# A setup stage reordered: W's transfers first, filler transposes on TensorE, zero points on GpSimd, lora_B's low parts on VectorE

**Profile.** How to read it: one execution, slowest core, us unless ns; L and a number is a source line. 1 busy time by engine, 2 the same in 40 slices (tenths; PEclk the granted TensorE clock), 3 DMA queues, 4 the chain that set the end, 5 groups by cost and what they waited for, 6 DMA issues and landing times.

```text
span 191.5 us, 4014 instructions
## 1 busy us (share of the span) xinstructions
PE 170.5 (89%) x1328; PEld 119.9 (63%) x1328; DVE 127.4 (67%) x309; ACT 73.7 (39%) x166; POOL 69.1 (36%) x97
## 2 busy tenths in 40 slices
PE   2879969998989969979979979989999999899993
PEld 1757633665656747556656755656778868588881
DVE  3689996585684595995477467556764499554951
ACT  0477661545653616543542653463332301022000
POOL 6266983003313507663542733103132832310000
PEclk9999996999999999999999999999999999999999
DMA  4997900497473632766251253414213355524993
GB/s 138 306 278 181 310 27 14 157 266 269 162 245 96 232 105 79 234 200 214 67 165 48 65 168 81 126 55 137 74 55 123 120 162 166 133 98 139 378 345 125
DMA packets 25260, 30.36 MB, mean 159 GB/s; under 512 B 7416, under 2 KB 16504, under 8 KB 25240
## 3 DMA queue, kind: packets, MB, share of 16 engines
q1 hardware_dynamic: 21440, 20.05, 33.0%
q0 software_dynamic: 3328, 9.96, 17.3%
q10 hardware_dynamic: 472, 0.09, 0.2%
HBM read 19.34 MB, written 6.55 MB: 135 GB/s over the span
## 4 chain that ended last, share of the span: by engine, by line
PE 53%; DVE 33%; issue 5%; DMA 4%; ACT 4%; SPq 1%; DVEq 0%; ACTq 0%
PE ps_all L1201 15%; PE ps_all L1150 6%; DVE xT_all L601 5%; DVE c L608 5%; PE ps_all L1052 5%; PE ps_all L1117 4%; DMA x_all<-in_L_cond_base_weight 4%; DVE x_all L601 3%; PE ps_all L1106 3%; PE ps_all L1154 3%; PE ps_all L1033 3%; DVE W L601 2%; DVE f L601 2%; PE ps_all L1345 2%; DVE zall L601 2%
## 5 line engine op out<-in xcount | busy, mean ns | idle before, releaser
L1201 PE MATMUL ps_all<-G,xT_all 128*128 128x512 f32 x192 | 52.5, 404 | 0.0
L1201 PEld LDWEIGHTS ps_all<-G,xT_all 128*128 128x128 f32 x192 | 34.2, 189 | 8.6 <-issue 2.6
L341 POOL DMA_INDIRECT wsel<-in_L_cond_W_sess,idx_w x16 | 16.2, 1014 | 52.1 <-PE ps_all L1106 46.7
L489 ACT ACTIVATE gel<-ps_all,bsess 128x256 f32<-128x256 f32 x64 | 25.1, 475 | 22.1 <-PE ps_all L1106 22.1
L353 POOL DMA_INDIRECT lz<-L_z_dram,idx_l x16 | 15.9, 994 | 28.8 <-PE ps_all L1188 27.2
L601 DVE TENSOR_TENSOR xT_all<-ps_all,xT_all 128x512 fp32r<-128x512 f32 (+2 forms) x37 | 18.8, 509 | 10.0 <-ACT xT_all L423 9.4
L1150 PE MATMUL ps_all<-W,cT 128*128 128x512 f16 x64 | 21.1, 380 | 2.3 <-DVE x_all L601 2.3
L362 POOL DMA_INDIRECT WT<-L_dram,idx_l x16 | 15.3, 957 | 16.2 <-PE ps_all L1205 12.9
L423 ACT ACTIVATE xT_all<-ps_all 128x512 fp32r<-128x512 f32 (+1 forms) x36 | 15.5, 456 | 14.6 <-PE ps_all L1188 6.3
L601 DVE TENSOR_TENSOR f<-f,bias 128x512 f16<-128x512 f16 x16 | 6.8, 424 | 20.8 <-ACT f L423 20.8
L601 DVE TENSOR_TENSOR x_all<-x_all,ps_all 128x512 f32<-128x512 f32 x23 | 14.7, 681 | 8.5 <-PE ps_all L1345 8.3
(11 more groups left out here) (181 smaller groups left out, 275.4 us busy)
## 6 DMA issues: line engine op xcount, KB each, us to landing
out<-x_all SPq DMA_DIRECT2D x16, 256.0 KB, 2.7
x_all<-in_x SPq DMA_DIRECT2D x3, 1024.0 KB, 5.4
az<-AT SPq DMA_DIRECT2D x44, 64.0 KB
L_dram<-xT_all SPq DMA_DIRECT2D x4, 512.0 KB, 3.7
Wbs<-AT SPq DMA_DIRECT2D x20, 64.0 KB
x_all<-in_L_ffn_W SPq DMA_DIRECT2D x2, 512.0 KB, 4.2
x_all<-in_L_cond_base_weight SPq DMA_DIRECT2D x2, 512.0 KB, 7.6
x_all<-in_L_cond_lora_B_w SPq DMA_DIRECT2D x4, 256.0 KB, 7.5
```

The costliest lines, as they stand in the source:

```text
L341: nc.gpsimd.indirect_dma_start(wsel[:, u, :], None, W_sess.rearrange("s c h -> (s c) h"), bass.IndirectOffsetOnAxis(idx_w[:, t:t + 1], 0)) ...
L489: nc.scalar.activation(gel[:, j, :], ps[j][:, 0:TH], ACT.Gelu, bias=bsess[:, BT * t + j:BT * t + j + 1]).then_inc(s_gelu, 1)
L1201: mm(dst, xT_all[:, t, a * KC + j, :], G[:, c, j, :], start=i == 0, stop=False, skip_group_check=True)
```

**Timings so far.**

| | before |
|---|---|
| time, median of 3 | 191.45 us (191.12 to 193.1) |
| profiled execution | 193.21 us, span 191.5 us |
| TensorE busy | 170.5 us (89%) |
| VectorE busy | 127.4 us (67%) |
| ScalarE busy | 73.7 us (39%) |
| GpSimd busy | 69.1 us (36%) |
| chain of waits, by engine | PE 53%, DVE 33%, issue 5%, DMA 4%, ACT 4% |

**Computes.**

```python
def dequantize(qweight, qzeros, scales):
    q = qweight[:, None, :] >> shifts[None, :, None] & 15
    z = qzeros[:, :, None] >> shifts[None, None, :] & 15
    ...
    W = (q - z[:, None, :]) * scales[:, None, :]

# layer 0
h = gelu(einsum('bct,bch->bht', xm, W_sess[session_ids]) + b_sess[session_ids][:, :, None])
c = (einsum('bht,hs->bst', h, W2) + b2[None, :, None]) * tmask[:, None, :]
x = x + (c.astype(f16) @ dequantize(qweight, qzeros, scales) + bias)

# layer 1
y = x @ base_weight.T + base_bias
y = y + (x @ lora_A[adapter_ids].T) @ lora_B[adapter_ids].T
H = y @ W.T + b
z = y @ A
...
weights = top-k-masked softmax of H's first E columns and z @ LiMEs.T, per pair of steps
x = x + H + (z * (weights @ LiMEs)) @ Bmat * scaling
```

**Change tried.** The sync queue opens with W's two transfers and Wb's four quarters; the ids move to ScalarE's queue, W2 and b2 to the sync queue behind x0. GpSimd converts the zero points; VectorE does the lora_B subtractions, two ahead of make_c(0) and two ahead of make_c(1). TensorE transposes the identity into an unused bank ten times ahead of the id product and twice behind it. VectorE makes the id row after four small operations. G_products, b_session, D2, hidden and cond change their order on TensorE.

```diff
@@ sync @@
-            for i, ids in ((0, sess_ids), (3, chan_counts)):
-                sp.dma_start(ids_i[0:1, i, :], row(ids)).then_inc(dma["ids"], 16)
             for i in range(2):
                 sp.dma_start(W_raw[:, 2 * i:2 * i + 2, :],
                              W[2 * i * P:2 * (i + 1) * P, :].rearrange("(m p) o -> p m o", p=P)).then_inc(dma[f"W{i}"], 16)
-            for i in range(2):
-                sp.dma_start(Wb_raw[:, 2 * i:2 * i + 2, :],
-                             Wb.rearrange("(p j) d -> p j d", j=KC)[:, 2 * i:2 * i + 2, :]).then_inc(dma[f"Wb{i}"], 16)
+            for j in range(KC):
+                sp.dma_start(Wb_raw[:, j, :], Wb.rearrange("(p j) d -> p j d", j=KC)[:, j, :]).then_inc(dma[f"Wb{j}"], 16)
...
             load_x("x0", 0, 2)
+            for h in range(2):
+                sp.dma_start(W2s[HID * h:HID * h + HID, :], W2).then_inc(dma["w2"], 16)
+            sp.dma_start(b2col[:, :],
+                         b2.rearrange("(n a) -> n a", a=1).unsqueeze(0).to_broadcast([BT, C, 1])).then_inc(dma["w2"], 16)
@@ gpsimd @@
             for t in range(NW):
                 gather_w(t)
+            pool.wait_ge(s_qz, 1)
+            nc.gpsimd.tensor_copy(zero16.rearrange("p (m e) -> p e m", e=8), qz_nib).then_inc(s_z16, 1)
             mask_w(0)
             band(hmask[:, :, :], [[-C, BT], [0, RK]], C)
             pool.sem_inc(s_hmask, 1)
             mask_w(1)
-            lB_lo(0)
-            lB_lo(1)
-            lB_lo(2)
-            lB_lo(3)
             mask_w(2)
             mask_w(3)
@@ scalar @@
-            for i, ids in ((2, lora_ids), (1, seq_lens)):
+            for i, ids in enumerate((sess_ids, seq_lens, lora_ids, chan_counts)):
                 act.dma_start(ids_i[0:1, i, :], row(ids)).then_inc(dma["ids"], 16)
...
-            for h in range(2):
-                act.dma_start(W2s[HID * h:HID * h + HID, :], W2).then_inc(dma["w2"], 16)
-            act.dma_start(b2col[:, :],
-                          b2.rearrange("(n a) -> n a", a=1).unsqueeze(0).to_broadcast([BT, C, 1])).then_inc(dma["w2"], 16)
...
-            act.wait_ge(s_qz, 1)
-            copy(zero16.rearrange("p (m e) -> p e m", e=8), qz_nib).then_inc(s_z16, 1)
@@ vector @@
-            dve.wait_ge(dma["ids"], 64)
-            nc.vector.tensor_copy(ids_row, ids_i[0:1, :, :].rearrange("p i n -> p (i n)")).then_inc(s_row, 1)
             dve.wait_ge(s_masks, 1)
             nc.vector.tensor_copy(ident16[:, :], ident[:, :]).then_inc(s_const, 1)
...
+            dve.wait_ge(dma["ids"], 64)
+            nc.vector.tensor_copy(ids_row, ids_i[0:1, :, :].rearrange("p i n -> p (i n)")).then_inc(s_row, 1)
...
+            def lB_lo(m):
+                rows = slice(m * P, (m + 1) * P)
+                dve.wait_ge(s_lBhi, m + 1)
+                lo_of(lBs[:, 1, :, rows].rearrange("p j (a r) -> p j a r", r=RK),
+                      lB_raw[m].rearrange("p a j r -> p j a r"),
+                      lBs[:, 0, :, rows].rearrange("p j (a r) -> p j a r", r=RK)).then_inc(s_lBlo, 1)
...
             WT_lo(0)
             Wb_lo(0)
-            dve.wait_ge(s_bsp, 1)
-            nc.vector.tensor_copy(bsess[:, :], bs_psum).then_inc(s_bs, 1)
-            WT_lo(1)
             dve.wait_ge(s_fAp, 1)
...
+            WT_lo(1)
             Wb_lo(1)
             WT_lo(2)
...
             Wb_lo(2)
+            dve.wait_ge(s_bsp, 1)
+            nc.vector.tensor_copy(bsess[:, :], bs_psum).then_inc(s_bs, 1)
             WT_lo(3)
             Wb_lo(3)
+            dve.wait_ge(dma["q"], 16)
+            link(ts_(q_i, q_i, q_shift[:, 0:1], None, ALU.logical_shift_right))
+            dve.wait_ge(s_z16, 1)
+            dve.wait_ge(dma["sc"], 16)
             dve.wait_ge(s_WTlo, KC)
...
-
-            dve.wait_ge(dma["q"], 16)
-            link(ts_(q_i, q_i, q_shift[:, 0:1], None, ALU.logical_shift_right))
-            dve.wait_ge(s_z16, 1)
-            dve.wait_ge(dma["sc"], 16)
             link(unpack(0))
             link(unpack(1))
+            link(unpack(2))
             time_mask(0)
-            link(unpack(2))
+            lB_lo(0)
+            lB_lo(1)
             make_c(0)
             time_mask(1)
...
             A_lo(0)
             A_lo(1)
+            lB_lo(2)
+            lB_lo(3)
             make_c(1)
             time_mask(2)
             z_split()
@@ tensor @@
-            pe.wait_ge(s_const, 1)
+            def keep_busy(n):
+                for i in range(n):
+                    nc.tensor.transpose(ps_f[:, 0:P], ident[:, :], ident[:, :])
+
+            pe.wait_ge(s_const, 2)
+            keep_busy(10)
             pe.wait_ge(s_row, 1)
             mm(ps[4][:, 0:4 * NB], ones2[0:1, :], ids_row, start=True, stop=True).then_inc(s_idp, 1)
-            pe.wait_ge(s_const, 2)
+            keep_busy(2)
...
+            G_products(0)
             b_session()
-            G_products(0)
+            G_products(1)
             D2()
-            G_products(1)
+            G_products(2)
             hidden(0)
-            G_products(2)
+            G_products(3)
             cond(0)
-            G_products(3)
             hidden(1)
```

More of the change, by code:

```diff
@@ L174, in ps_l48 @@
             return ps[2 + (t + 1) % 2][:, TH + P:TH + P + ZW]
-        names_dma = ["ids", "w2", "bsess_in", "W0", "W1", "fA", "li", "q", "qz", "sc", "bias", "lA", "Wb0", "Wb1", "bb",
+        names_dma = ["ids", "w2", "bsess_in", "W0", "W1", "fA", "li", "q", "qz", "sc", "bias", "lA", "Wb0", "Wb1", "Wb2", "Wb3", "bb",
                      "crow_in", "bz_in", "Bm", "lrow", "x0", "x1", "x2", "x3", "x4"] + [f"lB{m}" for m in range(KC)]
@@ L364, in gather_L @@
                     bass.IndirectOffsetOnAxis(idx_l[:, t:t + 1], 0)).then_inc(s_Lr[u], 16)
[L366 to L372, removed]
             pool.wait_ge(s_ids, 1)
@@ L442, in Wb_hi @@
             def Wb_hi(j):
-                act.wait_ge(dma[f"Wb{j // 2}"], 16)
+                act.wait_ge(dma[f"Wb{j}"], 16)
                 copy(Wbs[:, 0, j, :], Wb_raw[:, j, :]).then_inc(s_Wbhi, 1)
```

**Effect.** New time over old: 1.0078, so slower.

The changed kernel takes 193.13 us (median of 20, 192.64 to 195.21); the kernel before took 191.74 us (median of 20, 191.12 to 194.05). The ratio is 1.0078, with a 95% interval of 1.005 to 1.0107: slower by 0.8%.

The account below looks back on a forecast made before the run. VectorE was taken to pace the kernel until about 28 us, TensorE from there on; -1.8 - 1.8 + 0.8 = -2.8 us, less a little swallowed by waits, took 191.45 to 188.9 us, range 187.2 to 191.4.

Parts of the forecast that it names:

- The opening: Kernel start: W issued 0.7 us earlier, Wb's first quarter landing sooner; included in the -1.8 us for z_columns' start.
- the rest of that term: Before z_columns: VectorE net -2.5 us, but make_c(0) hardly before 24.9 us; within the -1.8 us for z_columns' start.
- The clock: z_columns, 30 to 40 us: granted clock 0.87 after TensorE idling; with most idle time gone, full rate throughout, -1.8 us.
- The disturbance by GpSimd: From 18.60 to 24.5 us GpSimd's lora_B subtractions slow four VectorE operations, costing about 3.8 us.
- The delay of z_split: Before the first FFN product: two lora_B subtractions (1.35 us) ahead of make_c(1) and z_split, +0.8 us.
- The other side named: Fillers delay id row and W's transposes 1.3 us, low clock elsewhere, VectorE loses 2.7 us: 193.5 us; over-1%-slower chance 0.08.
- a shift at the front reaches the end: Behind 60 us TensorE is nearly always busy, so the gain should be carried to the end.

**Why the prediction was wrong.**

The main cause of the slowdown is the id row, a 1x256 row of ids that VectorE makes from four small transfers. The change issues all four on ScalarE's queue, the last of them at 1.91 us, while the sync queue asks for 1 MB of W from 0.80 us on. The row is made at 5.74 us and not at 2.61 us, and TensorE, whose program has the id product ahead of W's transposes, starts those at 7.70 us and not at 5.28 us. The kernel before with this one edit took 192.71 us against 191.29 us, 1.42 us more, where the whole change costs 1.39 us (193.13 against 191.74 us); the changed kernel with the ids put back took 191.3 us, the time of the kernel before. "At full clock" below means executions without a stretch at half clock.

- **The opening was counted as a gain; it is a loss.** The prediction put the start of z_columns (the routed part's products) 1.8 us earlier, "and this includes what the opening gives: W issued 0.7 us earlier". This is the step that failed. It took W's issue for what TensorE waits for and did not ask what becomes of the ids once W is ahead of them. z_columns started 0.85 us later (29.89 against 29.04 us). With the ids put back it started at 27.62 us, 1.42 us earlier than before, and make_c(0), the VectorE step that the prediction put at 24.9 us, at 24.78 us, so the rest of that term was about right.
- **The clock was read from one execution.** This step failed too. The prediction took the 0.84 us products of z_columns, and the granted clock of 0.87 from 30 to 40 us, for a property of that stage, caused by TensorE's idle time, and counted 1.8 us for curing it. In the profiled execution the half clock did cost about that there, 1.67 us. But in 31 of 50 executions of the kernel before there is no such stretch anywhere, so nothing was there to be won in the median; and the changed kernel still holds one in 6 of 20 executions, in its profile at 71 us. Idle time of TensorE came ahead of all three stretches that a profile shows (busy for 1.30 of 3 us, 2.48 of 4 and 2.58 of 4), and so far the reasoning holds. It was not enough by itself: with the ids put back TensorE was busy for 2.70 of the 4 us ahead of z_columns, and the products took 0.42 us; and the kernel before kept the full clock behind 4 us with 2.31 us of work. The Trainium skill, in "TensorE: Matmul & The Clock Gate", section "Part 1: The HAM clock gate (the "warmup" mystery)", warns that the cold stretch at a kernel's start is run-variable. The stretches told of here lie in mid-kernel, and whether one comes, and where, changed from one execution to the next.
- **The disturbance by GpSimd was right.** VectorE's unpack operations went from 1.40 and 1.67 us back to 0.43 and 0.69 us.
- **The delay of z_split was right in size.** z_split is the VectorE work that the first FFN product waits for, and the change puts two subtractions ahead of it. The prediction said +0.8 us. TensorE waited 0.84 us for it. With the two subtractions moved a little earlier, into VectorE's idle time, the changed kernel became 0.35 to 0.70 us faster (the two were timed in different series), and 0.87 us faster once the ids were in time (190.36 against 191.23 us, at full clock and in one series).
- **The other side named was half right.** The prediction feared that twelve filler transposes would hold back the id row and W's transposes by 1.3 us and named 193.5 us for that case. The time came out near that, but for another reason: W's transposes did start 2.42 us late, yet the row was late by itself; without the fillers they still started at 7.19 us, and the time at full clock fell by 0.50 us at most.
- **That a shift at the front reaches the end was right.** The 2.27 us that putting the ids back wins at z_columns are still there at 55 us, in full.

With the terms as they were measured, the sum is +0.85 + 0 + 0.84 = +1.69 us in place of -2.8 us; the medians differ by 1.39 us.

Why transfers issued a microsecond behind W land so late is shown in part. Four ids on the sync queue ahead of W are in time; behind W's first issue, on ScalarE's queue, they are not, in the changed kernel and in the kernel before alike. The ids were ready 3.73 us after the last one's issue, 0.2 KB each, with the 16 DMA engines busy throughout from 2 to 5 us (345 GB/s). The Trainium skill, in "DMA: Bandwidth & Descriptors", section "Issuing engines are not separate DMA queues", says that transfers from all issuing engines run on the same 16 DMA engines; its section "Queues, rings and completion order" adds that a transfer's semaphore increment lands only after all earlier writes of that DMA engine, across its queues. The trace fits both and proves neither: whether the data of the ids or only their completion was held back no run here tells apart.

What stays open: with the ids put back the changed kernel starts z_columns 1.42 us earlier than before, and still only equals it at the end (191.23 and 191.18 us at full clock). The wait for z_split takes 0.87 us of that. Of the remaining half microsecond some 0.35 us may be no more than the difference between the two series, as the profile of the kernel before was taken in the slower one.

**What to carry to other kernels.**

When a bulk transfer is moved to the front, list the small transfers that it now precedes and find the first in-order engine that waits for one of them; here transfers of 0.2 KB that were ready 3 us later cost more than asking for a megabyte 0.7 us earlier could win. A separate issuing queue gave no protection here; issue ahead of the bulk transfer did. And before the granted clock of one stage goes into a sum, see whether the median execution has that low stretch at all: a profile is one execution.

**What the runs showed of the hardware that was not expected.**

The stretch at half clock, a granted clock of 0.57 on average over the 4 us that hold it, adds 2.5 us to the kernel before (193.72 against 191.18 us) and 1.9 us to the changed one (194.91 against 193.02 us). In the three profiles that hold one it sat at 29 to 33 us in the kernel before, and at 71 to 75 us in the changed kernel and in the kernel before with late ids. TensorE had idled for over a third of the time just ahead of each, and was busy for 3.7 to 4 of the 4 us within; but 4 us with TensorE busy for 2.31 us passed at full clock, in the kernel before (67 to 71 us).

TensorE's first transposes run slower than later ones, with fillers ahead of them and without: in the changed kernel a filler takes 430 ns and a transpose of W 421 ns with a weight load of 230 ns, one of the stream later on 274 and 140 ns, while the granted clock of the windows reads 1.00 at both. Ten fillers from 1.72 to 4.11 us did not change that when 1.96 us of idle time followed them (without fillers W's transposes take 422 ns), nor when only 0.22 us followed (404 ns, ids put back). How long it lasts differs: the four transposes behind W's still took 414 ns each in the changed kernel and in the kernel before with late ids, and 276 ns without fillers or with the ids put back.

GpSimd took 2.91 us (16.00 to 18.91 us) for the conversion of the zero points that had cost the chain 1.84 us on ScalarE, and one VectorE subtraction beside it took 1.62 us, where the others take 0.67 us.
